# Edge dot products as one VectorE instruction a row, and one similarity part made by ScalarE

**Profile.** One profiled execution on the slowest core, in us unless ns is written; L12 is line 12 of the kernel. 1 busy time (PEld: TensorE's weight loads), 2 busy tenths in 40 slices (PEclk: granted clock), 3 DMA queues, 4 the chain that ended last, 5 costly groups with the idle time before them and its releaser, 6 DMA issues.

```text
span 1385.8 us, 24347 instructions
## 1 busy us (share of the span) xinstructions
PE 1163.8 (84%) x9944; PEld 870.8 (63%) x9944; DVE 778.5 (56%) x931; ACT 605.8 (44%) x2314; POOL 153.5 (11%) x163
## 2 busy tenths in 40 slices
PE   0135888888898887759689999999999999999994
PEld 0014676776676665547566777777777777766763
DVE  5589999999999999988362001211000042223343
ACT  4664898889898888747311100000000000023232
POOL 1021232322222222123000000000000000000000
PEclk9757899989899999989989999999999999999997
DMA  5532665666666645236635565468888888744430
GB/s 123 114 79 98 186 233 193 223 191 233 187 220 200 233 160 214 109 132 234 241 95 167 176 194 181 144 213 288 308 287 305 295 298 301 230 147 136 140 98 19
DMA packets 130975, 264.24 MB, mean 191 GB/s; under 512 B 18997, under 2 KB 77535, under 8 KB 127833
## 3 DMA queue, kind: packets, MB, share of 16 engines
q1 hardware_dynamic: 126499, 252.87, 54.6%
q10 hardware_dynamic: 4334, 9.39, 2.9%
HBM read 180.63 MB, written 81.60 MB: 189 GB/s over the span
## 4 chain that ended last, share of the span: by engine, by line
PE 50%; DVE 39%; ACT 6%; issue 3%; DMA 2%; SPq 0%; DVEq 0%; ACTq 0%
PE banks L951 39%; DVE arena L1193 8%; DVE arena L1191 8%; DVE arena L1159 6%; DVE arena L1224 4%; DVE arena L1155 2%; DVE r_t L1150 2%; PE banks L872 2%; PE banks L764 1%; DMA sim_sum<-arena 1%; PE banks L818 1%; ACT countsT L505 1%; ACT arena L518 1%; DVE arena L1148 1%; DVE arena L1168 1%
## 5 line engine op out<-in xcount | busy, mean ns | idle before, releaser
L951 PE MATMUL banks<-arena 125*128 125x375 bf16 (+3 forms) x2600 | 422.9, 323 | 6.1 <-DVE arena L1259 4.6
L951 PEld LDWEIGHTS banks<-arena 125*128 125x128 bf16 (+1 forms) x2600 | 297.3, 115 | 126.8 <-issue 4.0
L744 PE MATMUL banks<-arena 128*128 128x375 bf16 x650 | 223.1, 357 | 88.3 <-issue 29.9
L518 ACT CAST arena<-banks 128x750 bf16<-128x750 f32 (+1 forms) x225 | 167.5, 745 | 87.5 <-PE banks L747 74.8
L627 ACT COPY arena<-banks 128x375 f32<-128x375 f32 (+1 forms) x48 | 17.8, 423 | 350.6 <-PE banks L951 350.6
L747 PE MATMUL banks<-arena 128*128 128x125 bf16 x650 | 154.2, 237 | 0.0
L746 PE MATMUL banks<-arena 128*128 128x125 bf16 x650 | 154.1, 237 | 0.0
L722 PE MATMUL gx<-arena 125*128 125x364 bf16 x425 | 81.8, 351 | 72.6 <-DVE arena L1159 72.5
L1191 DVE TENSOR_TENSOR arena<-iota,countsT 128x4992 bf16<-128x4992 bf16 (+2 forms) x50 | 137.9, 2759 | 3.2 <-PE cnt L751 3.2
L1193 DVE TENSOR_TENSOR arena<-arena,countsT 128x4992 bf16<-128x4992 bf16 (+2 forms) x50 | 137.9, 2758 | 1.7
L744 PEld LDWEIGHTS banks<-arena 128*128 128x128 bf16 x650 | 70.2, 108 | 106.3 <-issue 57.9
(11 more groups left out here) (233 smaller groups left out, 1525.5 us busy)
## 6 DMA issues: line engine op xcount, KB each, us to landing
arena<-sim_sum SPq DMA_DIRECT2D x50, 1562.5 KB, 6.7
arena<-count_all SPq DMA_DIRECT2D x50, 781.2 KB, 4.5
sim_sum<-arena SPq DMA_DIRECT2D x50, 562.5 KB, 2.8
arena<-in_edge_attr SPq DMA_DIRECT2D x24, 952.0 KB
count_all<-arena SPq DMA_DIRECT2D x25, 781.2 KB, 4.2
count_ctrl<-arena SPq DMA_DIRECT2D x25, 781.2 KB, 5.9
arena<-count_ctrl SPq DMA_DIRECT2D x25, 781.2 KB, 4.4
sim_sum<-arena SPq DMA_DIRECT2D x25, 437.5 KB, 2.5
```

Of the source, the lines that this page charges most:

```text
L518: nc.scalar.copy(st_c[b % 2][:, :, lo:hi, :], ps[:, 0:hi - lo, B:3 * B].rearrange("p c (m n) -> p m c n", n=B)).then_inc(S["set_out"], 1)
L744: nc.tensor.matmul(to[:, 0:3 * B].rearrange("p (k n) -> p k n", n=B), hot[:, SRC, i, :], hot[:, HI:CTL + 1, i, 0:B], start=first, stop=Fal ...
L951: last = nc.tensor.matmul(to[h][:, 0:HALF[h]].rearrange("p (b n) -> p b n", n=B), lhs, piece[:, lo:hi, r, :], start=(s == 0 and p3 == 0), ...
```

**Old kernel.**

| stretch (us) | length | PE busy | DVE busy | ACT busy | POOL busy |
|---|---|---|---|---|---|
| 0 to 35 | 35 | 2.7 | 20.1 | 16.8 | 4.1 |
| 35 to 50 | 15 | 3.6 | 9.7 | 6.5 | 3.3 |
| 50 to 70 | 20 | 2.6 | 9.3 | 15.6 | 0.6 |
| 70 to 100 | 30 | 10.1 | 24.7 | 22.9 | 6.5 |
| 100 to 580 | 480 | 398.0 | 472.5 | 401.7 | 118.3 |
| whole span | 1385.8 | 1163.8 | 778.5 | 605.8 | 153.5 |

**Computes.**

```
L0:  h = relu((x + segment_sum(x[src], dst)) @ new_w.T + lin_b)      # new_w from a GRU step
L1:  messages by edge type (2 types), segment_sum, relu
L2:  q = l2norm(question);  edge_sim = l2norm(edge_attr, axis=1) @ q  # 53125 dot products of 128
     two rounds:  x = 0.5 x + 0.5 segment_sum(x[src] * edge_sim, dst) / deg
L3:  messages by edge type (9 types), segment_sum, GRU cell
after each:  x = layernorm(x + layer(x))
```

**Modification.** Three things. The products with the question vector and their sums, which were one DVE multiplication over the chunk, one DVE reduction of a third of its rows and one ACT instruction for each other row, become one DVE instruction a row. The LO part of the second batch's one-hot tiles is made by ACT, one scaled copy a tile, in place of a third of a DVE multiplication; PE waits for it before that batch. In turns -1 and 0 ACT copies the count row (`tab` to `tab_s`) ahead of the squares; and one of nine evictions moves from the end of a turn to the next.

```diff
--- before.py
+++ after.py
@@ -178,6 +178,7 @@
         rest = sb("rest", [B, JM])
         ssq, norm2, normr, rnorm, dots = (sb(n, [B, 2, JM]) for n in ("ssq", "norm2", "normr", "rnorm", "dots"))
         earlier = sb("earlier", [B, JM, JP], BF16)
+        lo_s = sb("lo_s", [128, 2, NS])
         tab_s = sb("tab_s", [B, 2, KEYS], BF16)
         iot_i = sb("iot_i", [128, 129], I32)
...
@@ -519,6 +520,28 @@
                                    ps[:, 0:hi - lo, B:3 * B].rearrange("p c (m n) -> p m c n", n=B)).then_inc(S["set_out"], 1)
                     nc.scalar.copy(st_s[u % SLOTS_S][:, first:first + hi - lo, :], ps[:, 0:hi - lo, 0:B]).then_inc(S["set_out"], 1)
+            def scaled(b):
+                batch = batches(b)[1]
+                hot = hots(1, batch)
+                act.wait_ge(S["hot_all"], 2 * b + 2)
+                if b:
+                    act.wait_ge(S["hot_used"], 2 * b)
+                for i, t in enumerate(batch):
+                    last = nc.scalar.activation(hot[:, LO, i, :], hot[:, ALL, i, :], ACT.Copy, scale=lo_s[:, b % 2, t:t + 1])
+                last.then_inc(S["hot_lo"], 1)
+            def row_out_of_psum(n):
+                act.wait_ge(S["table_done"], n + 1)
+                if n >= 2:
+                    act.wait_ge(S["rhs_ready"], n - 1)
+                nc.scalar.copy(tab_s[:, n % 2, :], tab[0:B, :]).then_inc(S["tab_ready"], 1)
+                act.wait_ge(S["tab_ready"], n + 1)
+                nc.scalar.copy(tab, zrow[:, 0:KEYS]).then_inc(S["tab_out"], 1)
             def spread(n):
                 w = JS[n]
@@ -540,7 +563,7 @@
                         act.wait_ge(S["recip_done"], n - 1)
                     nc.scalar.activation(normr[:, n % 2, 0:JS[n]], norm2[:, n % 2, 0:JS[n]], ACT.Sqrt).then_inc(S["norm_out"], 1)
                 if 0 <= i - 3 < NB:
-                    evict(i - 3, range(5, SETS))
+                    evict(i - 3, range(4, SETS))
                 n = i + 3
                 if 0 <= n < NC and i > 0:
                     squares(n, range(0, min(12, JS[n])))
@@ -555,21 +578,15 @@
                         act.wait_ge(S["feat_done"], b - 1)
                     for h, batch in enumerate(batches(b)):
                         nc.scalar.copy(fields(b, h), slots[:, 0:6, b % 2, batch.start:batch.stop].unsqueeze(3).to_broadcast([128, 6, len(batch), 4]))
+                    nc.scalar.copy(lo_s[:, b % 2, :], slots[:, LO, b % 2, :])
                     nc.scalar.copy(ftab[:, b % 2, :, 0], slots[:, CTL, b % 2, :])
                     nc.scalar.copy(ftab[:, b % 2, :, 3:12], slots[:, T9, b % 2, :].unsqueeze(2).to_broadcast([128, NS, 9])).then_inc(S["slots_read"], 1)
                     act.wait_ge(S["slots_read"], b + 1)
                     nc.scalar.copy(slots[:, :, b % 2, :], zrow[:, 0:7 * NS].rearrange("p (f s) -> p f s", s=NS)).then_inc(S["slots_out"], 1)
-                m = i + 2
-                if 0 <= m < NC:
-                    act.wait_ge(S["prod_done"], m + 1)
-                    if m >= 2:
-                        act.wait_ge(S["sims_done"], m - 1)
-                    for j in range(JS[m] * 2 // 3):
-                        last = nc.scalar.activation(attr_buf[m % 2][:, j, :], attr_buf[m % 2][:, j, :], ACT.Identity, accum_out=dots[:, m % 2, j:j + 1])
-                    last.then_inc(S["dots_done"], 1)
                 if i <= 0:
                     if 0 <= i + 1:
                         spread(i + 1)
+                        row_out_of_psum(i + 1)
                     squares(n, range(0, JS[n])) if n >= 0 else None
                 elif n < NC and JS[n] > 12:
                     squares(n, range(12, JS[n]))
@@ -592,20 +609,15 @@
                 n = i + 1
                 if 0 <= n < NC and i > 0:
                     spread(n)
-                if 0 <= n < NC:
-                    act.wait_ge(S["table_done"], n + 1)
-                    if n >= 2:
-                        act.wait_ge(S["rhs_ready"], n - 1)
-                    nc.scalar.copy(tab_s[:, n % 2, :], tab[0:B, :]).then_inc(S["tab_ready"], 1)
-                    act.wait_ge(S["tab_ready"], n + 1)
-                    nc.scalar.copy(tab, zrow[:, 0:KEYS]).then_inc(S["tab_out"], 1)
+                if 0 <= n < NC and i > 0:
+                    row_out_of_psum(n)
                 b = i - 3
                 if 0 <= b < NB:
                     act.wait_ge(S["l0_done"], b + 1)
                     nc.scalar.copy(hT[:, b * B:(b + 1) * B], acc0).then_inc(S["h_out"], 1)
                 if 0 <= i - 2 < NB:
-                    evict(i - 2, range(0, 5))
+                    evict(i - 2, range(0, 4))
+                    scaled(i - 2)
             def transposed(turn):
                 for c in range(7):
@@ -728,6 +740,8 @@
                 pe.wait_ge(S["feat_done"], b + 1)
                 for h, batch in enumerate(batches(b)):
                     pe.wait_ge(S["hot_full"], 2 * b + h + 1)
+                    if h == 1:
+                        pe.wait_ge(S["hot_lo"], b + 1)
                     hot = hots(h, batch)
                     for s in range(NB):
                         if bucket_of(s) not in batch:
@@ -1190,7 +1204,9 @@
                     field = fields(b, h).unsqueeze(3).to_broadcast([128, 6, nt, 32, 4])
                     v.tensor_tensor(hot[:, ALL:SRC + 1], numbers, field[:, ALL:SRC + 1], ALU.is_equal).then_inc(S["hot_all"], 1)
                     dve.wait_ge(S["hot_all"], turn + 1)
-                    last = v.tensor_tensor(hot[:, LO:HI + 1], hot[:, ALL].unsqueeze(1).to_broadcast([128, 3, nt, 32, 4]), field[:, LO:HI + 1], ALU.mult)
+                    k = LO + h
+                    last = v.tensor_tensor(hot[:, k:HI + 1], hot[:, ALL].unsqueeze(1).to_broadcast([128, 3 - h, nt, 32, 4]), field[:, k:HI + 1], ALU.mult)
                     last.then_inc(S["hot_full"], 1)
             for i in range(FIRST, LAST):
@@ -1221,12 +1237,12 @@
                 if 0 <= n < NC:
                     w = JS[n]
                     dve.wait_ge(S["square_done"], n + 1)
-                    v.tensor_tensor(attr_buf[n % 2][:, 0:w, :], attr_buf[n % 2][:, 0:w, :],
-                                    q_n[:, :].unsqueeze(1).to_broadcast([B, w, D]), ALU.mult).then_inc(S["prod_done"], 1)
-                    dve.wait_ge(S["prod_done"], n + 1)
                     if n >= 2:
                         dve.wait_ge(S["sims_done"], n - 1)
-                    v.tensor_reduce(dots[:, n % 2, w * 2 // 3:w], attr_buf[n % 2][:, w * 2 // 3:w, :], AXX, ALU.add).then_inc(S["dots_done"], 1)
+                    for j in range(w):
+                        last = v.tensor_tensor_reduce(attr_buf[n % 2][:, j, :], attr_buf[n % 2][:, j, :], q_n[:, :], 1.0, 0.0,
+                                                      ALU.mult, ALU.add, dots[:, n % 2, j:j + 1])
+                    last.then_inc(S["dots_done"], 2)
                 if i == 0:
                     memory_gru()
                 if i == 1:
```

More of the change, by code:

```diff
@@ L252, in program @@
         nov_p = gx[0:1, 440:441]
-        names = """half_done piece_last tab_ready tab_out ld_edges ld_edges2 ld_x ld_w ld_q iota_done consts keys_done fields_done attr_dead square_done prod_done dots_done
+        names = """hot_lo half_done piece_last tab_ready tab_out ld_edges ld_edges2 ld_x ld_w ld_q iota_done consts keys_done fields_done attr_dead square_done prod_done dots_done
             norm_in norm_out recip_done sims_done fq_done oh_ready table_done ranked rhs_ready routed slots_read slots_out feat_done hot_all
```

**Effect.** New time over old: 1.0464, so slower.

The changed kernel took 1452.79 us, median of 4 runs (1449.09 to 1455.1), against 1386.94 us for the kernel before on the same chip: a ratio of 1.0464, 95% interval 1.045 to 1.0479. It is slower by 66 us. The profiled execution has a span of 1448.8 us, 63 us more than before.

A forecast was written before the change was run, and what follows sets the result against it. DVE was taken to bound the matrix-building loop; its turn growing by 0.45 us adds some 11 us and the first turns give back 15 us: 1387.5 + 11 - 15 = 1383.5, rounded to 1383 us, range 1352 to 1417 us.

The forecast's parts named there:

- The step that failed: ACT, per turn: loses 3.2 us, gains about 3 us, stays just off the path; TensorE may stand up to 3 us.
- The row instructions: DVE, per turn: 17 added row instructions at 0.27 us each, 4.6 us, against 3.3 us removed.
- My strongest way to a slower kernel: DVE rows: delivering the sum stops the overlap, a row costs 0.35 us, the turn grows by 1.8 us, time 1415 us.
- The third of a multiplication: DVE, second batch: one third of its multiplication removed, 2.56/3 = 0.85 us a turn.
- The first turns: DVE waited 24.6 us for ACT's count row copy; with squares and dots no longer ahead, about 15 us back.

**Why the prediction was wrong.**

I forecast 1383 us with a range of 1352 to 1417 us, faster more likely than not; the kernel took 1452.8 us.

**The main cause is the scaling on ScalarE, and the wait that it gives TensorE.** Without the scaling and its wait, with VectorE making all three parts again and the row instructions and the early copy kept, the kernel took 1378.6 us against 1387.4 us for the kernel before; with the scaling, 1452.8 us. The scaling costs 74 us, and everything else in the change together gains 9 us.

**The step that failed** said that ScalarE stays just off the path, and that TensorE may stand up to 3 us a turn before the second batch, which fits its present idle time. It was wrong in three ways:

- The stand is longer. ScalarE comes to the scaling only behind the eviction of a set that TensorE has just finished, and its twelve tiles are 0.30 us apart, 3.6 us, where I had put about 3 us for tiles and copy together. TensorE stood 4.2 us before the scaled batch in the turn at 303 us, and 114.1 us in all 25 blocks, 4.6 us each.
- Only about half of the standing went into idle time that was there. From the first block to the last, TensorE's idle time rose from 538.8 - 450.7 = 88.1 us to 599.6 - 461.0 = 138.6 us (length less busy time), while 105 us of standing before the scaled batches fell into this part. The 50.5 us that were added are most of the 60.8 us by which it grew.
- I did not price slower matmuls after a stand. In the turn at 303 us the granted clock was 0.53 in the next 6.4 us, the 1.2 GHz level for nearly all of them, and tiles came 0.55 us apart in place of 0.295 us. Eleven tiles at 0.255 us more are 2.8 us. No stand was followed by more; after two of the 25 stands no tile was slow, and the kernel before has slow tiles too, 139 of 650 against 253.

So standing is the larger part. The span with the scaling is 71.0 us longer than without it: TensorE is busy for 16.8 us more with the same 9944 matmuls, and idle for 54.2 us more. The chain went over from VectorE (39% of it before, 5% after) to TensorE and ScalarE (50% and 6% before, 71% and 16% after), and a turn grew from 22.45 to 24.98 us in the mean.

The end of the building, where VectorE bounds nothing, shows the price unhidden. From the start of one first layer to the next it is 737.7 - 715.9 = 21.9 us with the change and 676.4 - 661.3 = 15.1 us before, 6.7 us more, and in the turn ahead of these 21.2 and 15.6 us, 5.6 us more. These two make 12.3 of the 15.7 us by which the time after the start of the last block grew, a part that I had left out of the sum.

On the clock, the Trainium skill (TensorE: Matmul & The Clock Gate, What's actually happening) says that the array is throttled by default and that recent activity releases it. By that rule a stand can be paid for twice. The trace agrees for most stands: 4.2 us without a matmul, then 0.53.

**It is the dependence, more than ScalarE's load.** From the first block to the last ScalarE was busy for 18.3 us of a mean turn of 22.45 us before, and for 19.1 us of 24.98 us with the change: it had a little more to do, and was idle for longer. With the same scaling placed ahead of the spreading and the evictions the kernel took 1422.4 us, 30 us better, and no TensorE wait ended with the scaling. The other 44 us stayed. By that kernel's trace ScalarE then waited for VectorE's tiles, VectorE's next chunk waited for ScalarE (52.2 us in 20 waits), and TensorE waited for the first layer's copy on ScalarE (86.4 us in 19 waits); that these waits make up the 44 us is read from the trace and was not tried by itself. Load does matter beside it: with the scaling kept and the old dot products back, ScalarE had eleven more rows a turn and the kernel took 1485.6 us.

**The row instructions: right that they cost VectorE little, and cheaper than put.** I estimated 0.27 us a row and 4.6 us a turn. They are 0.213 us apart (0.17 to 0.24 in single steps), 3.6 us for 17 rows, against 3.3 us removed. Without the scaling a turn took 22.63 us in the mean, 0.18 us more than before, with VectorE making all three parts as before. My strongest way to a slower kernel, a row of 0.35 us, did not occur; the kernel got slower by another way. The Trainium skill (VectorE: DVE Perf Modes, Two Vector instructions with no wait between them) says that an operation that writes out its accumulator is two instructions. The trace agrees: each row shows a main instruction of 0.28 us and an accumulator read of 0.08 us, and the next row starts together with that read:

```profile
304.40 0.28 DVE L1243 CUSTOM_DVE_ANT_0 arena<-arena,q_n 125x128 f32<-125x128 f32 x1
304.62 0.07 DVE L1243 DVE_READ_ACCUMULATOR2_ANT dots<- 125x1 f32 x1
304.62 0.28 DVE L1243 CUSTOM_DVE_ANT_0 arena<-arena,q_n 125x128 f32<-125x128 f32 x1
```

(the timeline of DVE in the changed kernel: start us, us, line, operation, out<-in)

**The third of a multiplication: the size was right, but the gain did not reach the time.** For 12 tiles it fell from 2.56 to 1.76 us, 0.80 us against the 0.85 us that I counted. But VectorE no longer set the turn; it stood for 3.0 us before its next chunk, until ScalarE had made the count row's copy at 320.6 us.

**The first turns: right.** I expected about 15 us; the first block starts 13.5 us earlier. With the early copy alone it starts 9.4 us earlier, and the kernel took 1379.8 us against 1387.4 us. In the changed kernel a 13.0 us wait of VectorE for a square root on ScalarE is left. ScalarE had stood for 10.7 us before that, until the load of the node features (`xa`) had landed.

**What to carry to other kernels.**

Moving a piece of work to an engine with idle time helps only if nobody waits for it at the place where it ends up. Here saving 0.8 us a turn on the bounding engine put 3.6 us of another engine between a producer and a consumer that had handed over directly. Before such a move, lay the three engines' turns side by side, find when the new step's input is there and when its consumer arrives, and add to a stand of TensorE the slower matmuls that follow it. And when a change has several parts, time them apart: this one held a part that gained 7.6 us (the early copy), one that lost 74 us (the scaling), and the row instructions. These changed little without the scaling: that kernel and the one with the early copy alone are 1.3 us apart. Beside the scaling they were worth 33 us.

**What the runs showed that I had not expected.**

POOL's busy time fell from 153.5 to 63.4 us with the same 163 instructions. Before, its 17-element product took 2.27 us beside DVE's product of 2.36 us, and its `norm` operation 2.95 us beside a DVE comparison of 2.97 us. These are rows of the timeline of the kernel before (start us, us, engine, line):

```profile
318.81 2.36 DVE L1224 TENSOR_TENSOR arena<-arena,q_n 125x2176 f32<-125x2176 f32 x1
318.98 2.27 POOL L448 TENSOR_TENSOR simv<-dots,rnorm 125x17 f32<-125x17 f32 x1 [16.81 <-DVE rnorm L1219]
...
322.31 2.97 DVE L1191 TENSOR_TENSOR arena<-iota,countsT 128x5376 bf16<-128x5376 bf16 x1
322.44 2.95 POOL L459 TENSOR_SCALAR norm<-ssq 125x17 f32<-125x17 f32 x1
```

Beside the short row instructions the same product took 0.38 us:

```profile
303.73 0.38 POOL L449 TENSOR_TENSOR simv<-dots,rnorm 125x17 f32<-125x17 f32 x1 [24.39 <-DVE rnorm L1235]
```

In these rows the POOL operation ends about 0.1 us after the DVE instruction beside it, and for the short one that instruction is a row that ends at 304.03 us. The Trainium skill (GPSIMD Engine Reference, 1. Specifications) lists the SBUF interfaces as shared with VectorE, with contention where a DVE instruction has two SBUF inputs. That agrees with these rows. It brought nothing here, as POOL was not on the chain.

ACT's scaled copy of 128x128 bf16 takes 0.30 us from one to the next, no less than the square with an accumulator of 125x128 (0.29 us), although it has no accumulator to read.
